# A transformer layer in one kernel: routing picks spread over more head pairs, and a recut seam between attention and the expert stage

### What does this kernel compute?

```python
q = (query @ w_q + b_q);  k = (query @ w_k + b_k);  v = (query @ w_v + b_v)
logits = einsum('bthd,bThd->bhtT', q, k) * rsqrt(128)        # heads of 128, causal mask
weights = softmax(logits - 1e10 * (1 - mask))
attn = einsum('bhtT,bThd->bthd', weights, v) @ w_o + b_o
x = layernorm(x + attn)

shared = silu(x @ Ws_gate) * (x @ Ws_up) @ Ws_down           # 352 hidden
scores = softmax(x @ W_router)                               # 8 experts, the best 2 are taken
routed = sum over the 2 best e of scores[e] * ((silu(x @ We_gate[e]) * (x @ We_up[e])) @ We_down[e])   # 176 hidden
x = layernorm(x + routed + shared)
```

### What does the change do?

- In the routing of batches 0 to 2, the chain of small VectorE operations that shifts the scores and picks two experts goes from the second routing pair into the third, each operation a step of its own with an attention step in between; placing goes into a fourth routing pair, in the same way. The output bias is added by GpSimd at the start of a batch and no longer after it.
- The last pair of attention has its own list: it leaves out the q and k projections of the first head of a pair that doesn't exist (4 steps) and has instead the turns of token tile 0 and the split of the shared gate and up weights. The remaining steps after it (`TAIL`) mix the output products with the turns of the last unit, and the statistics of the last batch stand behind their output products.
- In `feed_forward` VectorE makes the low parts of all expert weights, GpSimd none; the pad rows of the experts' slots are written at the start of the kernel; the picks stand among the chunks one by one; the turns of tile 4 go into the last round of the routed stage.
- In the last stage ScalarE's final norms stand about a chunk later, and VectorE's sums earlier.

```diff
 def attention_schedule(refresh=False, first=False, route=0, final=False):
+    before = steps
+    if final:
+        unread = [s for s in steps if s["kind"] in ("q", "k") and s["head"] == 2]
+        steps = [dict(s) for s in steps if s not in unread]
+        for k, s in enumerate(s for s in steps if "full" in s):
+            s["full"] = k
+        for c, s in enumerate(s for s in unread if s["part"] == 0):
+            steps.append(dict(kind="front", c=c, bank=s["bank"], banks=1, frees=("tok_low", c + 1), place=s["place"]))
+        steps += [dict(kind="shared", m=m, place=57.25 + 8 * m) for m in range(2)]
+        steps.sort(key=lambda s: s["place"])
...
     if route == 2:
...
-        insert(46.5, dict(kind="shift"))
-        insert(49.5, dict(kind="softmax"))
-        for part in range(4):
-            insert(53.5 + 5 * part, dict(kind="pick", part=part))
     if route == 3:
+        for part in range(2):
+            insert(2.5 + 5 * part, dict(kind="shift", part=part))
+        insert(11.5, dict(kind="softmax"))
+        for part in range(15):
+            insert(16.5 + 4 * part, dict(kind="pick", part=part))
+    if route == 4:
         insert(6.5, dict(kind="rank", bank=1, banks=1, frees=("a_placed", 1)))
-        insert(12.5, dict(kind="slots"))
+        for part in range(6):
+            insert(10.5 + 3 * part, dict(kind="place", part=part))
...
+    TAIL = outs[:1] + left[:3] + outs[1:2] + left[3:] + outs[2:]
+    TAIL += [dict(kind="stats", k=s["j"], place=s["place"] + 2.25) for s in TAIL if s["kind"] == "o"]
+    TAIL += [dict(kind="moments", place=len(TAIL) + 2.5)]
...
-                    with pe.Fori(ROUTES + 1, PAIRS) as g:
+                    with pe.Fori(ROUTES + 1, PAIRS - 1) as g:
                         run(g + (B - 1) * PAIRS, STEPS)
-                    run(B * PAIRS, TAIL)
+                    run(B * PAIRS - 1, FINAL_STEPS)
+                    run(B * PAIRS, TAIL, route=B - 1)
...
 (feed_forward, VectorE)
-                weight_low(dve, 0)
-                low("T", 0)
-                for k in range(NB // 2):
-                    rt.add_stats(dve, LAST, k)
-                rt.add_moments(dve, LAST)
-                chunk(0, 0)
+                hidden_out(0, 0)
+                weight_low(dve, 0)
+                hidden_low(0, 0)
+                low("F", 6)
                 chunk(0, 1)
...
+                weight_low(dve, 1)
                 chunk(1, 2)
-                rt.pick_part(dve, LAST, 3)
+                weight_low(dve, 2)
+                tabulate()
                 chunk(2, 0)
                 add_shared(1)
-                rt.place_run(dve, LAST, rankB[:])
-                rt.place_slots(dve, LAST)
+                weight_low(dve, 6)
                 chunk(2, 1)
                 low("T", 3)
+                weight_low(dve, 5)
                 chunk(2, 2)
-                tabulate()
                 chunk(3, 0)
                 add_shared(2)
+                weight_low(dve, 4)
...
 (feed_forward, GpSimd)
-                for k in range(NB // 2):
-                    rt.add_bias(pool, LAST, k)
                 rt.add_rstd(pool, LAST)
...
-                weight_low(pool, 3)
-                weight_low(pool, 1)
-                weight_low(pool, 2)
-                weight_low(pool, 4)
-                pool.wait_ge(*lows_after(4))
-                pool.memset(pads, 0.0).then_inc(pads_set, 1)
...
-                weight_low(pool, 5)
-                weight_low(pool, 6)
...
                 rt.columns(pool, LAST, 0, x_stage)
```

More of the change, by code:

```diff
@@ L141, in attention_schedule @@
         routing_steps(steps, route)
+    before = steps
[8 more added lines that the diff above has]
+        steps.sort(key=lambda s: s["place"])
     last = {}
-    for lap in range(2):
-        for s in steps:
+    for lap, taken in enumerate((before, steps)):
+        for s in taken:
             if "frees" in s:
@@ L276, in set_consts, with set_pads @@
                            ALU.subtract).then_inc(self.consts_set, 1)
+    def set_pads(self, pool, pads, trash, k):
+        columns = pads[:, :, self.D + 1:self.D + 2]
+        if k == 0:
+            pool.memset(pads, 0.0).then_inc(self.pads_set, 1)
+            pool.wait_ge(self.pads_set, 1)
+        else:
+            pool.wait_ge(self.pads_kept, 16)
+        pool.iota(columns, [[P, self.E], [1, 1]], self.PAD_TARGET + trash * self.E * P, 1,
+                  allow_small_or_imprecise_dtypes=True).then_inc(self.pads_set, 1)
     def add_bias(self, pool, b, k):
@@ L355, in over_experts, with shift_scores @@
         return a[:].unsqueeze(2).to_broadcast([P, self.NB, self.E])
[L357 to L360, removed]
+    def shift_scores(self, dve, b, part):
+        if part == 0:
+            self.wait(dve, "a_read", b, 2)
+            dve.reduce_max(self.best[:], self.score[:], AX.X).then_inc(self.sems["a_link"], 1)
+        else:
+            self.wait(dve, "a_link", b, 8)
+            dve.tensor_tensor(self.score[:], self.score[:], self.over_experts(self.best), ALU.subtract).then_inc(self.sems["a_exp_in"], 1)
     def exps(self, act, b):
@@ L373, in pick_part @@
     def pick_part(self, dve, b, part):
-        score, first, rest, pick = self.score, self.first_hot, self.rest, self.pick
+        score, first, rest, pick, linked = self.score, self.first_hot, self.rest, self.pick, self.sems["a_link"]
         if part == 0:
             self.wait(dve, "a_exp_out", b, 1)
[L377 to L382, removed]
+            dve.reduce_sum(self.total[:], score[:], AX.X).then_inc(linked, 1)
+            return
@@ L383, in pick_part @@
+        self.wait(dve, "a_link", b, 8 + part)
+        if part == 1:
+            dve.reciprocal(self.total[:], self.total[:]).then_inc(linked, 1)
         elif part == 2:
-            self.link(dve, b, 17, dve.scalar_tensor_tensor(rest[:], first[:], -4.0, score[:], ALU.mult, ALU.add))
-            self.link(dve, b, 18, dve.reduce_max(self.top2[:], rest[:], AX.X))
+            dve.tensor_tensor(score[:], score[:], self.over_experts(self.total), ALU.mult).then_inc(linked, 1)
         elif part == 3:
-            self.first_of_equal(dve, b, 19, pick, rest, self.top2)
+            dve.reduce_max(self.top1[:], score[:], AX.X).then_inc(linked, 1)
+        elif part < 8:
+            self.first_of_equal(dve, b, part - 4, first, score, self.top1).then_inc(linked, 1)
+        elif part == 8:
+            dve.scalar_tensor_tensor(rest[:], first[:], -4.0, score[:], ALU.mult, ALU.add).then_inc(linked, 1)
+        elif part == 9:
+            dve.reduce_max(self.top2[:], rest[:], AX.X).then_inc(linked, 1)
+        elif part < 14:
+            self.first_of_equal(dve, b, part - 10, pick, rest, self.top2).then_inc(linked, 1)
+        else:
@@ L404, in place_run, with place_part @@
                           self.run[:].unsqueeze(1).to_broadcast([P, NB + 1, E]), ALU.add).then_inc(self.sems["a_placed"], 1)
[L405 to L413, removed]
+    def place_part(self, dve, b, part):
+        linked = self.sems["a_link"]
+        if part == 0:
+            self.wait(dve, "a_placed", b, 1)
+            dve.tensor_copy(self.run[:], self.posn[:, self.NB, :]).then_inc(linked, 1)
+            return
+        self.wait(dve, "a_link", b, 22 + part)
+        if part == 1:
+            dve.tensor_tensor(self.prod[:], self.first_hot[:], self.posn[:, 0:self.NB, :], ALU.mult).then_inc(linked, 1)
+        elif part == 2:
+            dve.reduce_sum(self.slot[:, 0, :], self.prod[:], AX.X).then_inc(linked, 1)
+        elif part == 3:
+            dve.tensor_tensor(self.prod[:], self.pick[:], self.posn[:, 0:self.NB, :], ALU.mult).then_inc(linked, 1)
+        elif part == 4:
+            dve.reduce_sum(self.slot[:, 1, :], self.prod[:], AX.X).then_inc(linked, 1)
+        else:
+            dve.tensor_copy(self.slot_index[:], self.slot[:]).then_inc(self.sems["a_slots"], 1)
     def columns(self, pool, b, choice, rows):
@@ L567, in layer @@
         rt = Routing(nc, ctx, passed, stream, x_stage, ident, bo_rows, w_router, B * T)
+        xT = [sb(ctx, f"xT_{p}", [P, DC, T], F32R) for p in ("high", "low")]
+        DS = ws_gate.shape[1]
+        shared_gu = [[x[:].rearrange("p c n -> p (c n)")[:, m * DC * DS:(m + 1) * DC * DS] for x in xT] for m in range(2)]
+        xT_rest = [x[:].rearrange("p c n -> p (c n)")[:, 2 * DC * DS:2 * DC * DS + BANK] for x in xT]
         with ExitStack() as st:
@@ L721, in _ @@
                     rest_of_batch(B - 2)
[L722 to L723 removed]
+                    with sp.Fori(ROUTES + 1, PAIRS - 1) as g:
+                        loads(g + (B - 1) * PAIRS, g, g + 1)
+                    load_o(B * PAIRS - 1, PAIRS - 1)
                 @block.tensor
@@ L827, in run @@
                                 made.then_inc(pv_done, 1)
+                            elif kind == "front":
+                                if s["c"] == 0:
+                                    pe.wait_ge(rt.sems["a_back"], rt.per["a_back"])
+                                for i in range(rt.TT):
```

(86 more changed lines are left out.)

223 lines of the change are left out of this document (132 added, 91 removed).

### What did one profiled run look like?

The page is one execution under the profiler, slowest core; times in us unless marked ns, Lnnn a source line. Parts: engine busy times, 40 slices in busy tenths (PEclk is TensorE's granted clock), DMA queues, the critical chain, the costliest instruction groups (busy, mean ns, idle before and its releaser), DMA issues. The chain is left out here.

```text
span 2246.1 us, 47392 instructions
## 1 busy us (share of the span) xinstructions
PE 2159.2 (96%) x13613; PEld 1935.4 (86%) x13613; DVE 1636.6 (73%) x4587; ACT 1279.3 (57%) x2779; POOL 859.2 (38%) x1030
## 2 busy tenths in 40 slices
PE   8999999999999999999999999999999999869996
PEld 6899999898888999898898998988899998759985
DVE  5777777778777777778777777777777776655557
ACT  4555555555655555656455556566555555526654
POOL 3333333334335333333244333342363333354454
PEclk9999999999999999999999999999999999789998
DMA  3001000010002100100002000100010000234453
GB/s 107 15 19 37 20 19 19 20 39 20 15 15 68 33 19 19 34 20 20 15 25 68 19 19 20 39 20 15 20 58 19 19 14 15 65 98 123 124 182 110
DMA packets 96596, 92.43 MB, mean 41 GB/s; under 512 B 7592, under 2 KB 87992, under 8 KB 96408
## 3 DMA queue, kind: packets, MB, share of 16 engines
q1 hardware_dynamic: 89928, 72.40, 11.0%
q0 software_dynamic: 6480, 17.77, 2.1%
HBM read 66.07 MB, written 24.07 MB: 40 GB/s over the span
## 5 line engine op out<-in xcount | busy, mean ns | idle before, releaser
L1037 POOL TENSOR_SCALAR probs<-probs,inverse 128x128 f32<-128x128 f32 (+7 forms) x512 | 383.6, 751 | 790.7 <-DVE inverse L961 790.2
L878 ACT ACTIVATE probs<-banks,shift 128x128 f32<-128x128 f32 (+7 forms) x512 | 379.6, 742 | 257.2 <-DVE shift L955 253.1
L884 ACT ACTIVATE probsT_high<-turnP 128x512 fp32r<-128x512 f32 (+2 forms) x640 | 323.3, 532 | 181.5 <-PE turnP L812 169.2
L965 DVE TENSOR_TENSOR probsT_low<-turnP,probsT_high 128x512 fp32r<-128x512 f32 (+2 forms) x640 | 375.5, 604 | 20.6 <-ACT probsT_high L884 14.9
L812 PE MATMUL turnP<-ident,probs 128*128 128x128 f32 x2304 | 339.3, 272 | 0.0
L952 DVE TENSOR_REDUCE row_max<-banks 128x1 f32<-128x128 f32 (+6 forms) x448 | 307.4, 686 | 0.5
L812 PEld LDWEIGHTS turnP<-ident,probs 128*128 128x128 f32 x2304 | 275.8, 140 | 30.1
L731 PE MATMUL unitP<-probsT_high,v_low 128*128 128x512 f32 (+2 forms) x640 | 253.0, 395 | 14.8 <-DVE probsT_low L965 14.1
L802 PE MATMUL banks<-kT_high,qT_high 128*128 128x512 f32 (+2 forms) x768 | 235.7, 361 | 10.0 <-DVE qT_low L931 3.8
L731 PE MATMUL unitP<-probsT_low,v_high 128*128 128x512 f32 (+2 forms) x640 | 230.5, 360 | 0.0
L731 PE MATMUL unitP<-probsT_high,v_high 128*128 128x512 f32 (+2 forms) x640 | 229.9, 359 | 0.0
(11 more groups left out here) (263 smaller groups left out, 5252.0 us busy)
## 6 DMA issues: line engine op xcount, KB each, us to landing
x_stage<-x_disp SPq DMA_DIRECT2D x71, 129.0 KB
raw_wqk<-in_L_attn_w_q SPq DMA_DIRECT2D x66, 128.0 KB, 2.2
raw_wqk<-in_L_attn_w_k SPq DMA_DIRECT2D x66, 128.0 KB, 2.3
raw_wv<-in_L_attn_w_v SPq DMA_DIRECT2D x33, 256.0 KB, 2.9
raw_wo<-in_L_attn_w_o SPq DMA_DIRECT2D x32, 256.0 KB, 2.7
w_routed<-y_rows SPq DMA_DIRECT2D x8, 1024.0 KB, 12.5
x_stage<-in_L_attn_query SPq DMA_DIRECT2D x8, 512.0 KB, 4.5
stream<-in_L_attn_query SPq DMA_DIRECT2D x4, 1024.0 KB, 5.9
```

The costliest lines, as they stand in the source:

```text
L878: act.activation(probs[quad][:, i, 0:keys], slot[:, at0:at0 + keys], ACT.Exp, bias=shift[:, row:row + 1], scale=SCALE, accum_out=row_sum[: ...
L884: act.activation(high, source, ACT.Copy).then_inc(turn_high, 1)
L965: dve.tensor_tensor(low, source, high.bitcast(F32), ALU.subtract).then_inc(turn_low_done, 1)
L1037: pool.tensor_scalar(r, r, inverse[:, row:row + 1], 1.0, ALU.mult, ALU.mult).then_inc(divided, 1)
```

### How long did it take before?

| | before |
|---|---|
| time, median of 3 runs | 2244.36 us (2243.7 to 2244.5) |
| profiled execution, its own time | 2247.89 us |
| its span | 2246.1 us |
| PE busy | 2159.2 us (96%) |
| DVE busy | 1636.6 us (73%) |
| ACT busy | 1279.3 us (57%) |
| POOL busy | 859.2 us (38%) |
| 500 to 1000 us (attention): PE busy, granted clock | 492.09 us, 1.00 |
| 1900 to 1960 us (seam): PE busy, granted clock | 47.36 of 60 us, 0.80 |
| 1960 to 1980 us: PE, DVE, POOL busy | 16.94, 16.30, 13.10 of 20 us, clock 0.91 |
| 1980 to 2000 us: PE, DVE, POOL busy | 13.58, 12.74, 15.29 of 20 us, clock 0.91 |
| 2000 to 2020 us: PE, DVE, POOL busy | 10.95, 4.80, 3.85 of 20 us, clock 0.66 |
| 2040 to 2060 us (routed experts): PE busy, granted clock | 20.00 of 20 us, 1.00 |
| 2200 to 2220 us (last tiles): PE, DVE busy | 17.65, 16.96 of 20 us, clock 1.00 |

### What was expected?

TensorE was taken to bound attention and the routed stage, with frequent waits in the seam between. Gains of 9 + 22 + 3 + 3 = 37 us led from 2244.4 to about 2207 us; predicted 2208 us, range 2192 to 2228 us.

### What happened to the run time?

The edit saved 1.4% of the run time.

| | before | after |
|---|---|---|
| time, median | 2244.35 us (2243.7 to 2244.5, 4 runs) | 2214.52 us (2211.31 to 2215.14, 4 runs) |
| ratio after to before | | 0.986, 95% interval 0.9844 to 0.9876 |
| span of the profiled execution | 2246.1 us | 2213.3 us |

The account below looks back on a forecast made before the run.

Parts of the forecast that it names:

- four steps: Gains forecast by place: last pair of attention about 9 us, seam 22, rest of attention 3, last stage 3.
- sends about 10 us earlier: Seam: sends start some 10 us earlier; with waits of 6.9, 9.8 and about 5 us gone, about 22 us gained.
- The feared other side: Seam: VectorE, with all splits, becomes the bound and the seam gains nothing; time 2252 us; chance of slower 0.04.
- The last pair's left-out projections: Last pair of attention: 24 matmuls of 394 ns left out, 9.5 us of TensorE work; about 9 us off.
- The picks: Attention: 14.1 us of waits for low parts of the probabilities, spread over the routing pairs; 3 us back.
- the step that failed: Last stage: turns of tile 4 are hidden and norms stand later, about 3 us gained.

### Why the time fell by 30 us, and why the last stage took part of it back

The forecast was 2208 us in a range of 2192 to 2228 us; 2214.5 us was measured. The direction and the range held, but of its four steps one had the wrong sign, two were too small and one was too large. That the sum lies within 7 us is partly luck: attention and seam were forecast at 34 us and gave 48, the last stage was forecast to gain 3 us and lost 16.

**The main cause: GpSimd no longer has weight splits ahead of its sends.** The seam fell from 106.2 to 76.2 us; with the six splits of the expert weights given back to GpSimd, and nothing else undone, it took 96.0 us and the kernel 2234.4 us, so 20 of the 30 us hang on this one move. A split that took GpSimd 3.19 us (128x1408) takes VectorE 1.62 us. GpSimd's splits wait for ScalarE's high parts, one of them 25.7 us, and the sends behind them wait with them; on VectorE they hold up no send, and VectorE's other operations no longer wait inside GpSimd's. The Trainium skill's "GPSIMD Engine Reference", section "Elementwise — side-by-side cycle accounting", gives 4497 against 2293 ns for such an operation of 2048 elements; the trace agrees, with 4.57 us on GpSimd and 2.29 us on VectorE for 88x2048.

The forecast had the mechanism, sends about 10 us earlier, and priced the seam at 22 us: 6.9 us of TensorE's wait for tile 0, 9.8 us of its wait for gathered rows, and 5 us of smaller waits and low clock. Those 10 us are the time between slots and first send in the kernel before (1971 and 1981 us). It was short because the slots themselves came 32 us earlier in the seam too (35 us after its start in place of 67), so that the first send came 41 us earlier (36 in place of 77). With the splits back on GpSimd the slots were ready 39 us into the seam and the sends began 68 us into it. So the 20 us are what the move is worth once the slots are early. The move alone, on the kernel before, was not run. By an estimate from its trace it could have brought the sends at most about 20 us forward there: 10 us between slots and sends, and up to 10 us in three small VectorE operations of the routing that took 4.5, 3.3 and 2.5 us and take about 0.2 us undisturbed. Waits and the low clock go together: between 1904 and 2010 us before the mean clock was 0.81, in the seam after it 0.93. The feared other side, VectorE as the seam's new bound, did not come: VectorE was busy in 52.0 of 76 us.

The other 10 us of the seam belong to the rest of the change: tile 0's turns, the splits of the shared gate and up weights and the statistics, all moved into attention (TensorE's wait of 6.9 us is gone), the pad rows written at the start, and the picks one by one among the chunks. With the statistics alone put back into the seam it was 3.3 us longer and the kernel took 2216.6 us, 2.1 us more, which is no more than the spread of the runs. The rest was not tried alone, so what each part gives, and which of them brings the slots forward, stays open.

**The last pair's left-out projections.** The forecast took 24 matmuls times 394 ns, 9.5 us. The duration of a record is not the time that a matmul costs, as they overlap: 24 such matmuls added back cost 6.4 us (2220.95 us), and attention ended 5.5 us later. This term was too large by about a third.

**The picks.** The forecast counted 3 us back from 14.1 us of waits. With the routing operations bunched again, in the pairs where they now stand and in otherwise the same kernel, the time was 2221.9 us, so against that order the spread gives about 7 us by the times and 6 us by the length of the three batches in the traces. The waits for the low parts fell from 14.1 to 4.3 us with the change, but bunching did not bring them back (3.3 us); it raised those for ScalarE's probabilities from 1.7 to 6.1 us. The step had the right sign and the wrong wait. Attention gained 18.0 us in all; about 4 to 5 us of it belong neither to the projections nor to the spread, give or take 2 us, the scatter of the end of attention among four kernels that share it. The bias added early, the move of the picks to later pairs and the tail's new order are what is left, and they were not tried by themselves.

**The last stage: the step that failed.** The forecast counted about 3 us of gain for turns of tile 4 that are hidden and for norms that stand later. The stage lost 16 us: 78.9 us before, 95.2 us after. The change was described as putting ScalarE's final norms a chunk later; that is wrong. Measured against the chunks of the last tiles they stand a chunk or two earlier, directly behind the moments of VectorE that they need. Norm 1 stood after chunk (5, 2), the third chunk of tile 5, and now stands in front of it; norm 4 stood after chunk (7, 0) and now stands in front of (6, 2). ScalarE works in the order of its program, and behind each norm stands the silu of the next chunk, which TensorE and VectorE wait for. The chain of waits of the changed kernel shows the ring once around (start us, us, what):

```profile
2145.88 1.20 DVE tokT_low L1735 x2
2147.07 1.32 DVE stats L1866 x4
2148.42 0.39 DVE moments L1869 x4
2149.15 1.92 POOL rstd L1944
2151.39 2.08 ACT x_stage L1700 x4
2153.46 0.49 ACT silu L1621
2153.98 0.70 DVE hidden L1772
2154.70 0.64 ACT hid_high L1627
2155.36 0.69 DVE hid_low L1778
2156.05 1.33 DVE stats L1866 x4
```

Statistics, power, norm, silu, hidden, high part, low part, next statistics: 9 to 10 us a round, with VectorE, GpSimd and ScalarE taking turns and TensorE outside. TensorE's wait for silu grew from 0.6 us in the last stage before to 15.7 us. ScalarE's group of norms in the last stage (busy us, mean ns, idle before and its releaser) puts a number on it; below it stands the same wait with the last stage's old order on both engines (total us, times, longest us):

```profile
L1700 ACT ACTIVATE x_stage<-stream,offset,rstd 128x256 f32<-128x256 f32 x32 | 16.6, 590 | 27.7 <-POOL offset L1946 27.5
```

```profile
ACT x_stage L1700 <- POOL offset L1946: 6.6, 8, 3.2
```

27.5 us of ScalarE's time went into waiting for GpSimd's offsets; with the old order it was 6.6 us, as in the kernel before. With ScalarE's norms alone back the kernel took 2204.8 us and the last stage 85.1 us; with VectorE's sums and moments back too, 2198.6 us and 80.3 us. So about 10 us are ScalarE's order and 5 to 6 us VectorE's, whose sums stood in front of the hidden of the chunk; VectorE's order was put back only together with ScalarE's. The turns of tile 4, which stayed hidden in the routed stage there, show no gain: 80.3 us against 78.9 us before. The mean clock of the stage was 0.88, and 0.91 with the old order.

### What carries over to other kernels?

- A shared engine in program order should have nothing that waits for another engine in front of work that others wait for. Put a consumer one step behind its producer: moved directly behind it, the norms made a ring of three engines and cost 10 us without a single instruction more on them.
- Where an engine has both a serial duty that others wait for (16 sends) and work that any engine can do, give the second away, even to a busier engine: 20 us here, from a move that added about 11 us of work to VectorE. GpSimd was not full; its splits waited for ScalarE, and the sends stood behind them.
- Price left-out matmuls by the distance of their starts, or by adding them back, not by the duration of a record: 6 us and not 9.5 us. And read an order of steps in the code of both versions before pricing it; a word like "later" says nothing until it is said later than what.

### What did the runs show of the hardware that was not expected?

- A 96x512 VectorE subtraction with two SBUF inputs took 6.03 us instead of 0.69 us: it began inside one GpSimd operation and ended only after the next one, which followed at once.
- GpSimd's power of 128x4 elements took 1.01 to 1.04 us in the kernel before, but 1.92 us three times in the last stage after, each time beside a VectorE sum of 1.22 us over two inputs that the new order puts directly behind the moments. With VectorE's old order all eight took 1.01 to 1.04 us. In the ring this small operation is the second longest link, and VectorE's order is part of why. A power of 128x8 elements takes 1.68 us in the seam, before and after.
- After the last attention step TensorE's sequencer took 2.9 us before the first product of the expert stage, in a gap that no other engine explains; before the change it was 1.1 us, and with the last batch's statistics taken out of the tail it was 1.2 us. Why is not shown.
